# Dense attention sums over values in halves of 256 queries; the first weight products move into the second group

## What was changed

Each sum over values of one block of keys is split in two matmuls of 256 queries for each head, and the eight pieces of a group go to steps 0 to 6 (two of them in step 3). The four chunks of first weight products go from the start to steps 6 and 7 of the second group (`g` = 1) of the first turn; they use ScalarE's two banks, and ScalarE copies them out instead of VectorE.

```diff
-        values_at = (1, 2, 4, 5)
+        values_at = ((0,), (1,), (2,), (3, 4), (5,), (6,), (7,), ())
...
-            def sum_values(b, g, t, written):
+            def sum_values(b, g, t, half, written):
-                if t == 0:
+                if t == 0 and half == 0:
...
+                q = slice(S // 2 * half, S // 2 * half + S // 2)
                 for h in range(4):
-                    last = nc.tensor.matmul(ps_pv[32 * h:32 * h + 32, :], V[:, t, 4 * g + h, :], P[:, g % 2, h, t, :],
-                                            start=t == 0, stop=t == NT - 1, skip_group_check=True)
-                if t == NT - 1:
+                    last = nc.tensor.matmul(ps_pv[32 * h:32 * h + 32, q], V[:, t, 4 * g + h, :], P[:, g % 2, h, t, q],
+                                            start=t == 0 and half == 0, stop=t == NT - 1, skip_group_check=True)
+                if t == NT - 1 and half == 1:
                     last.then_inc(pv_full, 1)
...
-            for chunk in range(4):
-                local.first_values(chunk, bank_d()).then_inc(d_full, 1)
...
-                        if j in values_at and values:
-                            sum_values(bv, gv, values_at.index(j), exps_written)
+                        if values:
+                            for piece in values_at[j]:
+                                sum_values(bv, gv, piece // 2, piece % 2, exps_written)
+                        if isinstance(b, int) and b == 0 and (g, j) in ((1, 6), (1, 7)):
+                            for chunk in (2 * j - 12, 2 * j - 11):
+                                local.first_values(chunk, bank_a()).then_inc(a_full, 1)
...
-                        if j == values_at[-1] and values:
+                        if values_at[j] and values_at[j][-1] == 7 and values:
                             act.wait_ge(pv_full, G * bv + gv + 1)
                             nc.scalar.copy(pv_sb[:], ps_pv[:]).then_inc(pv_free, 1)
+                        if isinstance(b, int) and b == 0 and (g, j) in ((1, 6), (1, 7)):
+                            for chunk in (2 * j - 12, 2 * j - 11):
+                                local.first_values(chunk, full()).then_inc(a_free, 1)
...
-            for chunk in range(4):
-                local.first_values(chunk, full()).then_inc(d_free, 1)
-            dve.wait_ge(d_free, ud.now() + DB)
-            local.first_values_taken()
...
+            def first_values(chunk, ps):
+                return nc.scalar.copy(M[0][:, 4 * chunk:4 * chunk + 4, :], ps[:].rearrange("p (h n) -> p h n", h=4))
...
-            def first_values(chunk, ps):
-                return nc.vector.tensor_copy(M[0][:, 4 * chunk:4 * chunk + 4, :], ps[:].rearrange("p (h n) -> p h n", h=4))
```

More of the change, by code:

```diff
@@ L158, in dense_attention @@
         CH = 2 + 2 * G + G + 1
-        A_SCORED = B * (2 + 4 * H) + 2 * (B - 1)
+        A_SCORED = B * (2 + 4 * H) + 2 * (B - 1) + 4
         A_LOWER = A_SCORED - 4 * H // 2
@@ L540, in body @@
                             local.first_guess(0)
-                        if j == values_at[-1] and values:
+                        if values_at[j] and values_at[j][-1] == 7 and values:
                             act.wait_ge(pv_full, G * bv + gv + 1)
                             nc.scalar.copy(pv_sb[:], ps_pv[:]).then_inc(pv_free, 1)
+                        if isinstance(b, int) and b == 0 and (g, j) in ((1, 6), (1, 7)):
+                            for chunk in (2 * j - 12, 2 * j - 11):
+                                local.first_values(chunk, full()).then_inc(a_free, 1)
+                            if j == 7:
+                                act.wait_ge(a_free, ua.now() + 2)
+                                local.first_values_taken()
                         if new and old:
@@ L1394, in full_g, with first_values_taken @@
                 return ps_g[n % NG]
+            def first_values(chunk, ps):
+                return nc.scalar.copy(M[0][:, 4 * chunk:4 * chunk + 4, :], ps[:].rearrange("p (h n) -> p h n", h=4))
+            def first_values_taken():
+                act.sem_inc(m0_taken, 1)
             def take_value_weights(layer, part):
@@ L1541, in scalar @@
             part.squares, part.first_guess, part.slot = squares, first_guess, slot
+            part.first_values, part.first_values_taken = first_values, first_values_taken
             dense.scalar(act, part)
@@ L1552, in constants @@
                     nc.vector.tensor_copy(mask[:, k], mask_f[:, k:k + 1, :].broadcast_to([128, 8, 2 * W])).then_inc(s_initv, 1)
-            def first_values(chunk, ps):
-                return nc.vector.tensor_copy(M[0][:, 4 * chunk:4 * chunk + 4, :], ps[:].rearrange("p (h n) -> p h n", h=4))
-            def first_values_taken():
-                dve.sem_inc(m0_taken, 1)
             def take_qk(T, j):
@@ L1723, in vector @@
             part = Kept()
-            part.constants, part.first_values, part.first_values_taken = constants, first_values, first_values_taken
+            part.constants = constants
             part.take_qk, part.squares, part.times_cos, part.norms = take_qk, squares, times_cos, norms
```

## What the kernel has to compute

```python
attn = softmax(einsum('bhqd,bhkd->bhqk', query, key) / scale)
out = einsum('bhqk,bhkd->bhqd', attn, value)
x = layernorm(x + out @ Wo + bo)
...
for i in range(6):                      # local layers
    x = attn_layer(shift_tokens(x), Wqkv[i], ..., Wo[i]) + x
    x = ffn_layer(shift_tokens(x), ...) + x
```

## Where the time went without the edit

| what | value |
|---|---|
| time, median of 3 (lowest to highest) | 1829.92 us (1823.69 to 1832.15) |
| profiled execution: its time, its span | 1833.0 us, 1831.2 us |
| mean granted TensorE clock (share of full) | 0.975 |
| busy: TensorE matmul | 1736.3 us (95%) |
| busy: VectorE | 1684.0 us (92%) |
| busy: ScalarE | 1334.8 us (73%) |
| busy: GpSimd | 1212.4 us (66%) |

### Its profile

The page is one execution under the profiler, slowest core; times in us unless marked ns, Lnnn a source line. Parts: engine busy times, 40 slices in busy tenths (PEclk is TensorE's granted clock), DMA queues, the critical chain, the costliest instruction groups (busy, mean ns, idle before and its releaser), DMA issues.

```text
span 1831.2 us, 49096 instructions
## 1 busy us (share of the span) xinstructions
PE 1736.3 (95%) x19999; PEld 1009.7 (55%) x20000; DVE 1684.0 (92%) x1540; ACT 1334.8 (73%) x2554; POOL 1212.4 (66%) x894
## 2 busy tenths in 40 slices
PE   7999997779999999999999999999999999999997
PEld 3233332446666656666666566666666666666665
DVE  6787886999999999999999999999999999999974
ACT  0465674767788778877887788778877887888753
POOL 3011114969698777877777877769877788777741
PEclk8699999899999999999999999999999999999999
DMA  5121211000011001110011010101100110001000
GB/s 167 53 62 46 63 39 37 7 11 16 13 48 42 17 9 33 48 42 9 18 28 47 13 43 16 28 12 49 42 16 9 32 48 16 9 18 28 14 13 24
DMA packets 61559, 58.87 MB, mean 32 GB/s; under 512 B 12912, under 2 KB 52016, under 8 KB 61344
## 3 DMA queue, kind: packets, MB, share of 16 engines
q1 hardware_dynamic: 61344, 55.83, 10.6%
HBM read 32.80 MB, written 4.39 MB: 20 GB/s over the span
## 4 chain that ended last, share of the span: by engine, by line
PE 62%; DVE 21%; ACT 6%; issue 5%; POOL 3%; DMA 1%; SPq 0%; DVEq 0%; POOLq 0%; ACTq 0%
PE ps_o L1237 11%; PE ps_g L1181 10%; PE ps_g L1225 9%; PE ps_s L1212 6%; PE ps_g L1190 4%; DVE rot L1623 4%; DVE ss L1601 4%; PE ps_g L1269 3%; PE ps_s L372 3%; PE ps_f L1283 3%; PE ps_o L389 3%; PE ps_g L367 3%; DVE ss_max L1575 2%; DVE PT L1591 2%; DVE den L1583 2%
## 5 line engine op out<-in xcount | busy, mean ns | idle before, releaser
L1058 POOL TENSOR_TENSOR rsin<-qk,scaled_tab 128x1024 f32<-128x1024 f32 x192 | 457.7, 2406 | 18.0 <-PE ps_s L372 13.5
L1181 PE MATMUL ps_g<-wqk,xs 128*128 128x512 f32 x768 | 405.0, 610 | 18.5 <-ACT qk L1405 11.0
L1237 PE MATMUL ps_o<-zT,M 128*128 128x256 f32 x1504 | 342.6, 381 | 0.0
L1452 ACT COPY zT<-ps_g 128x512 f32<-128x512 f32 x384 | 196.4, 597 | 182.2 <-PE ps_g L1225 182.2
L1237 PEld LDWEIGHTS ps_o<-zT,M 128*128 128x128 f32 x1504 | 284.8, 191 | 69.2 <-issue 33.5
L1190 PEld LDWEIGHTS ps_g<-ident,rot 128*128 128x128 f32 x1536 | 190.9, 142 | 215.6 <-issue 148.8
L1082 POOL TENSOR_TENSOR Pl<-Pl,rden_l 128x1024 f32<-128x1024 f32 x96 | 184.5, 1922 | 163.3 <-DVE rcos L1616 140.8
L1405 ACT COPY qk<-ps_g 128x512 f32<-128x512 f32 x376 | 225.3, 599 | 69.8 <-PE ps_g L1181 59.3
L1190 PE MATMUL ps_g<-ident,rot 128*128 128x128 f32 x1536 | 231.5, 274 | 10.7 <-ACT xnT L1476 10.0
L1616 DVE TENSOR_TENSOR rcos<-rcos,rsin 128x2048 f32<-128x2048 f32 x96 | 221.7, 2310 | 12.0 <-POOL rsin L1058 2.2
L1609 DVE TENSOR_TENSOR rcos<-qk,scaled_tab 128x2048 f32<-128x2048 f32 x96 | 223.8, 2331 | 9.7
(11 more groups left out here) (165 smaller groups left out, 2754.3 us busy)
## 6 DMA issues: line engine op xcount, KB each, us to landing
wqk<-in_wqk SPq DMA_DIRECT2D x24, 256.0 KB, 4.0
xs<-xF SPq DMA_DIRECT2D x168, 32.0 KB, 1.9
Q<-q_parts SPq DMA_DIRECT2D x48, 96.0 KB
K<-k_parts SPq DMA_DIRECT2D x48, 96.0 KB
xw<-xw SPq DMA_DIRECT2D x96, 48.0 KB, 1.9
wvT<-in_wvT SPq DMA_DIRECT2D x6, 512.0 KB, 3.9
wo<-in_wo SPq DMA_DIRECT2D x6, 512.0 KB, 4.5
scaled_tab<-in_tab SPq DMA_DIRECT2D x24, 128.0 KB
```

The lines of the kernel that those rows point to most:

```text
L1058: nc.gpsimd.tensor_tensor(r4[:, :, :, e, :], n4[:, :, :, 1 - e, :], sin[:, :, :, e, :].broadcast_to([128, 2, H, DH // 2]), ALU.mult).then_ ...
L1181: nc.tensor.matmul(bank_g("qk", T, j)[:], xs[:, it % 2, W + 128 * t:W + 128 * t + 128], wqk[:, S * j:S * j + S], start=True, stop=True).th ...
L1237: last = nc.tensor.matmul(ps_o[:, 0:256], M[(it // B) % 2][:, h, :], zT[:, h, 256 * half:256 * half + 256], start=h == 0, stop=h == H - 1)
L1452: nc.scalar.copy(zT[:, :, q0:q0 + W], full_g("z", T, w)[:].rearrange("p (h q) -> p h q", h=H)).then_inc(g_free, 1)
```

## On the chip

The kernel needs nearly the same time, 0.46% more.

The kernel became a little slower: 1837.8 us in the median of 20 runs (1828.9 to 1846.2) against 1829.1 us (1823.7 to 1834.6), a ratio of 1.0046 with a 95% interval of 1.0030 to 1.0062. The times after the change lie in two groups: 12 from 1829 to 1839 us (median 1833.1) and 8 from 1840 to 1846 us (median 1841.7). Their mean granted clocks are 0.974 or more and 0.971 or less, so both groups have to be explained.

The account below looks back on a forecast made before the run. It took TensorE and VectorE as nearly equal bounds in dense turns, TensorE alone at clock 0.50. Full-clock groups -3, turn starts -3.5, start nearly nothing, products +2: about -4.5 us, giving 1825 us, range 1812 to 1837.

Parts of the forecast that it names:

- The products: Second group of the first turn: moved weight products meet TensorE at half clock, some 4 us of work, little slack: +2 us.
- The start: Start of the kernel: taking the weight products out gives nearly nothing; first maximum only some 0.2 us sooner, awaiting K.
- The groups at full clock: Some 11 groups at full clock: one piece in nearly every step lets TensorE and ScalarE overlap, 0.3 us each: -3 us.
- The cost of the halves: Sums over values: a half piece takes about 0.55 to 0.6 us, adding about 0.6 us of TensorE work to a group.
- The starts of turns: Starts of turns: first piece a step earlier may shorten one of two half-clock stretches by 3 to 4 us: -3.5 us.
- The strongest way to slower: Three turns: thinly spread pieces do not lift the clock, half-clock stretches grow some 5 us each: 1842 us; slower 0.17.

## Looking back

### Why the prediction was wrong

The prediction was 1825 us, from 1812 to 1837, with a change within half a per cent as the likeliest outcome; the kernel takes 1837.8 us, 0.46% longer. The main cause is the move of the first weight products: with that move alone the kernel took 1835.4 us against 1827.8. The step that failed is the price of this move, +2 us: it delays the first turn by 7.07 us. VectorE closes each group's maxima with a short copy, here called a split; the distance between the first two splits grew from 11.0 to 18.1 us in each of the six traces that have the products ahead of the third group.

**The products: right place, wrong size.** The prediction put +2 us on them: "some 4 us of work with little slack", with the hope that they "may lift the clock for a while". They hold TensorE for 7.4 us, twice 3.71, because the clock is 0.50 throughout. At the start, before the change, twenty of the 32 matmuls took 2.06 us, from which an estimate for all is 3.3 us; "some 4 us" is thus nearer to their price there than to that at 0.50. The next group is bound by TensorE at 0.50 as well, so nothing takes the delay up again: 7.07 us of it arrive. The clock did not move during or behind them. With the four chunks set apart over the first two groups, where VectorE's maxima leave TensorE some slack, the delay fell to 3.8 us and the kernel took 1829.9 us. So the price is in the order, not in the copies by ScalarE, which take 0.58 or 0.59 us each in either place.

**The start: right.** Taking the copies off VectorE there was said to bring almost nothing, as K arrives later than the copies need. The first maximum ran at 33.87 us, 33.58 before.

**The groups at full clock: wrong.** They were to give 0.3 us each, -3 us in all, since one piece in each step lets TensorE and ScalarE overlap. They gave nothing. From split to split, the later groups of the second turn take 18.1, 15.9 and 12.4 us after, 18.0, 15.7 and 12.3 before. Over these three groups TensorE was busy 45.7 of 46.0 us before and 46.2 of 46.4 after, VectorE 39.3 and 39.6. The prediction read VectorE's idle time as what could be given back, but TensorE had hardly a gap that a smoother order could close. The cost of the halves was also put too low: a piece takes 0.64 us, not 0.55 to 0.6, which is 0.8 us more for a group (the 0.6 us that the prediction adds to a group do not follow from its own figures, which give 0.1 to 0.5). By itself it did not show: with the sums halved but left in their old steps the kernel took 1829.1 us against 1827.8, within the noise.

**The starts of turns: right in kind, for another reason, and larger.** One half-clock stretch was to become shorter, -3.5 us, because the first piece comes a step earlier. Both went away, and the second and third turns became 3.8 and 3.1 us shorter. What the traces show is that TensorE no longer waits for K at these starts. The waits had been 2.03 and 1.49 us; there is none in the traces with the whole change, and 0.29 us at most with the sums spread and the products left at the start. K is loaded behind the split of a turn's third group. Of the sum that falls into the turn's last group, five of the eight pieces stand behind that split, where two of four blocks stood before, so the turn ends later and K lands in time: from that split to the end of the first turn it is 8.4 us before, 11.3 after and 8.3 with the pieces packed at the old steps; in the second turn it is 10.9 before and 11.7 after. In the kernels that kept the old order in the first turn, a wait of 2.7 to 3.0 us stood at its end, and the clock fell behind it. That the wait brings the fall is argued from this coincidence; a run with K loaded earlier, and nothing else changed, was not made. The wait alone does not decide: at the start of the third turn, with the sums whole and only the products moved, TensorE waited 1.12 us and the clock stayed at 1.00; with the halves at the old steps and the products at the start it waited 1.14 us and the clock fell. So the third turn can lose its half-clock stretch without the spread, too: it took 63.6 us with only the products moved, 67.2 before.

**The strongest way to slower: half right.** It said that thin pieces (the halves spread one to a step) do not lift the clock, in each of three turns. They are late in the first turn alone. With the sums spread and the products left at the start, the clock rose some 7 us later and the first turn ended 3.4 us later, though the kernel was not slower: 1826.0 us against 1827.8, within the noise. In one traced execution of the whole change the clock did not rise in that turn at all; it was 0.50 until 111 us, and the dense block's end came 10.2 us later still. Packing the pieces in the first turn brought the rise forward to 78 us, but the wait for K and the fall came back.

**The sum by the runs.** Products +7.1, thin pieces in the first turn +3.6 (10.7 less 7.1), turn starts -6.9, the rest of the dense block +0.4: +4.2 us between the two traces, against 4.0 us measured between the medians for 12 of the 20 executions. The other 8 are 8.6 us longer in the median (1841.7 less 1833.1). One of their kind was traced, and it is the one with the late rise of the clock; that the 8 are all of this kind is argued from their times and their mean clocks of 0.966 to 0.971. They are why the whole change loses more, 8.8 us between the medians, than its two parts measured alone, which add up to 5.7 (+7.6 and -1.9). Why the clock rises in one execution and not in another with the same order of work stays open. The Trainium skill, "TensorE: Matmul & The Clock Gate", Part 1, says that the moment of the rise shifts by about half a microsecond from run to run; here it came near 87 us in two executions and near 111 us in a third, a far larger shift, and no run here shows what sets it.

### What to carry to other kernels

Work that is moved off one engine's queue has to be priced at the clock and the slack of the place to which it goes: the same matmuls cost almost nothing at the start, where TensorE waits for K (4.16 us once they are gone), and 7 us ahead of a group that TensorE binds at half clock. A change that evens out TensorE's work should be judged at its waits and at its clock, not at its busy share, which stayed at 95% in both profiles. Where a kernel's times fall into two groups, take traces of both before explaining the median.

### What the runs showed of the hardware

A fully busy TensorE can stay at half clock. Before the change it was busy 4.00 of 4.00 us with scores from 62 to 66 us at 0.50 of the 2.4 GHz, and no rise came; the rise came at 72.3 us, 2.7 us behind the start of the first sums. After the change, two stretches of 3.71 us of weight products did not bring one either. The Trainium skill, "TensorE: Matmul & The Clock Gate", Part 1, says that activity releases the throttle; the busy time of the profile does not tell which work does so here.

The record of the clock can fail. In one more trace of the kernel after (1838.0 us) the windows view gives a clock of 1.00, while the timeline has matmuls of 512 columns that begin 0.43 us apart, twice the 0.22 us that the same matmuls take at full clock (in the kernel before, at 94.77, 94.99 and 95.21 us):

```profile
74.00:78.00 4.00, 4.00 (x11) 1.19 (x10) 3.24 (x5) 2.72 (x6) 0.00 (x0) 1.00 0.29 98
```

```profile
74.29 0.63 PE L367 MATMUL ps_g<-K,Q 72*128 72x512 bf16 x1
74.72 0.63 PE L372 MATMUL ps_s<-Q,K 75*128 75x512 bf16 x1
75.14 0.63 PE L367 MATMUL ps_g<-K,Q 72*128 72x512 bf16 x1
```

Its mean of 0.990 is thus too high. The same page of the Trainium skill, in its caveats on these records, says that they have been seen to be unreliable; this trace agrees. The distance between the starts of equal matmuls is the safer sign. The start of a trace needs it too: in every trace here the record is 1.00 from 0 us to its first fall, though the same six projections of the kernel before, all at a recorded 1.00, took

```profile
8.95 5.49 PE L355 MATMUL ps_g<-lat,wU 64*128 64x512 f32 x6 [0.84 <-ACT lat L521]
...
23.07 2.84 PE L355 MATMUL ps_g<-lat,wU 64*128 64x512 f32 x6 [0.78 <-ACT lat L521]
```
